# A mixture-of-experts kernel on one core: pair one-hots moved to VectorE, the fourth map behind the first projection, later loads and an earlier branch

## The chip, the cores and the metric

The kernel runs on one core of a Trainium2 chip. The metric is the device time of one execution in microseconds. Before the change it is 78.45 us, the median of three runs (78.19 to 79.42).

## The reference

`x` is (32, 64, 256) float32, `cond_1024` (32, 256), the router (8, 256), `w1` (8, 256, 1024), `w2` (8, 1024, 256).

```python
rates = relu(x) * 0.001
c = cond[:, None, :] + cumsum(rates, axis=1)
fl = floor(c)
spikes = (fl - concatenate([floor(cond)[:, None, :], fl[:, :-1, :]], axis=1)) / 0.001
x_flat = spikes.reshape(2048, 256)
top_v, top_i = top_k(softmax(x_flat @ router_w.T), 2)      # 8 experts
top_v = top_v / sum(top_v)
for k in range(2):
    eid, gate = top_i[:, k], top_v[:, k]
    pos = rank of the token among those of its expert, keep = pos < 640
    h = gelu(x_flat @ w1[eid]);  y = h @ w2[eid]
    out = out + y * gate * keep
return x + out.reshape(32, 64, 256)
```

Most rows of `spikes` are zero and give nothing; the rest have a few non-zero channels.

## The kernel before, in words

The kernel is written out by hand: five engine programs, each in order, tied by semaphores. Nothing schedules them; the order of the work is the order of the code.

**Up to the maps.** SP loads `x` in eight parts, two of the eight `w2` matrices (one per expert, 1 MB each), writes all of `x` to the output, then loads the other `w2` matrices (line 340). The last two, of experts 6 and 7, wait at line 339 for the landing of gather 0. TensorE, VectorE and ScalarE find the spikes, and compact the active tokens into 256 slots (ST = 2 tiles of 128). Router, top 2 and ranks follow; `pair_at` says which column a slot gets in each expert's list of pairs (slot, expert), and `ev_start` and `places` say where its events (one non-zero channel of one slot) stand.

**The maps.** Experts are taken in four couples (`d` = 0 to 3, experts 2d and 2d+1). For expert `e` and each of the two slot tiles, three 128 x 128 one-hot or step matrices are made: `from_start` (line 965) and `from_end` (line 966, in `spare_sb`) on VectorE, and the pair one-hot, `slot_map[:, t, e, 0:PAIRS]`. VectorE makes the pair one-hots of experts 0 and 7 (line 968), GpSimd those of 1 to 6 (`map_pairs`, line 432). TensorE multiplies them in `make_map(d)` (line 610, 8 matmuls) into the PSUM tile `MAP[d]`. From it VectorE makes the row numbers of `w1` in `make_indices(d)`: `nth`, `ev_base`, `nth_chan`, `w_index` (lines 976 to 982). ScalarE copies the map (`take_map`, line 762). GpSimd issues gather `d`, an indirect DMA of 128 rows of `w1` (line 440), 512 KB. Between maps TensorE runs `keep_warm` (line 478), matmuls whose results nobody reads.

**The experts.** `hidden(d)` (line 635) multiplies the gathered rows by the map; ScalarE applies the gelu in two halves (line 769); `project(d)` (line 651) multiplies by the two `w2` matrices. VectorE scales by the gate (`take_y`, line 989), and `combine(d)` (line 660) adds into the slots. `take_pairs` (line 621) turns `pair_info`, made by six gate instructions on VectorE (lines 1013 to 1018), into per-pair gates; it waits for `info_set2`, which the last of the six raises. TensorE's order is

```python
hidden(0); make_map(3); project(0); take_pairs(); hidden(1); hidden(2); project(1)
combine(0); hidden(3); project(2); combine(1); project(3); combine(2); combine(3)
```

`MAP[3]` and `Y[1]` share a PSUM bank, as do `MAP[2]` and `Y[0]`; the waits on `map_out` guard them.

**The end.** GpSimd gathers the slots' rows of `x` (line 458, two DMAs); VectorE adds them to the result (line 1059), and GpSimd scatters it to the output (line 466, two DMAs, semaphore `added`). A count of checks, `verdict` (line 1062), says whether the inputs fit this fast path. If they don't, all of it is done again by a slow branch under an `If` on TensorE, ScalarE, VectorE and SP (lines 685, 794, 1066, 349); with these inputs it is not entered. Each of the four waits for `added` and for the verdict ahead of its `If`. At the block's end (line 60) every engine drains and meets the others.

Of the kernel before, what the change touches and what calls it, by code (L numbers as in the profile page):

```python
# [11 lines left out]
ALU = mybir.AluOpType  # L12
# [13 lines left out]
def adaln_ffn_kernel(nc, x, cond, router_w, w1, w2, out):  # L26
    B, T, H = x.shape
    E, _, FFN = w1.shape
# [9 lines left out]
    ST = 2  # L38
# [5 lines left out]
    D = E // 2  # L44
# [15 lines left out]
    with ExitStack() as ctx:  # L60
# [272 lines left out]
        def _(sp):  # L333
# [3 lines left out]
            for e in range(E):  # L337
                if e == E - 2:
                    sp.wait_ge(w1_in[0], 16)
                sp.dma_start(w2_sb[:, e, :, :], w2[e].rearrange("(f p) c -> p f c", p=P)).then_inc(w2_in[e], 16)  # L340
                if e == 1:
                    for g in range(XG):
                        sp.wait_ge(x_in[g], 16)
                    sp.dma_start(out_tiles, x_sb[:, :, :]).then_inc(copied, 16)
            sp.wait_ge(copied, 16)
            sp.wait_ge(added, 16 * ST)

            sp.wait_ge(verdict_set, 1)
            with sp.If(sp.value_load(verdict[0:1, 0:1]) != P * NV):
                with sp.Fori(0, TILES) as j:  # L350
                    sp.wait_ge(g_rates, j + 1)
                    sp.dma_start(g_x[:, :], x_tiles[:, bass.ds(j, 1), :].rearrange("p a c -> p (a c)")).then_inc(gx_in, 16)
# [8 lines left out]
                sp.dma_start(out_tiles, g_acc[:, :, :]).then_inc(out_done, 16)  # L361
                sp.wait_ge(out_done, 16)

        @block.gpsimd
        def _(pool):
# [79 lines left out]
            pool.wait_ge(pair_at_set, 1)  # L445
            for e in range(1, 4):
                map_pairs(e)
            gather(0)
            map_pairs(4)
            map_pairs(5)  # L450
            gather(1)
            map_pairs(6)
            gather(2)
            gather(3)
            pool.wait_ge(rows_clear, 1)
# [18 lines left out]
        def _(pe):  # L474
# [126 lines left out]
            def make_map(d):  # L601

                n = 0
                for e in (2 * d, 2 * d + 1):
                    pe.wait_ge(maps_set, e + 1)
                    if 0 < e < E - 1:
                        pe.wait_ge(pairs_mapped, e)
                    for edge in (from_start, from_end):
# [54 lines left out]
            for d in range(D - 1):  # L663
                make_map(d)
                keep_warm(WARM[d])
            hidden(0)
            make_map(D - 1)
            project(0)
            take_pairs()
# [12 lines left out]

            pe.wait_ge(added, 16 * ST)
            pe.wait_ge(verdict_set, 1)
            with pe.If(pe.value_load(verdict[0:1, 0:1]) != P * NV):
                pe.sem_inc(y_mm, 1)
                for k in range(KC):
# [41 lines left out]
        def _(act):  # L729
# [61 lines left out]
            gelu(3)  # L791
            act.wait_ge(added, 16 * ST)
            act.wait_ge(verdict_set, 1)
            with act.If(act.value_load(verdict[0:1, 0:1]) != P * NV):
                act.sem_inc(h_act, 1)
                with act.Fori(0, TILES) as j:
# [10 lines left out]
        def _(dve):  # L807
# [155 lines left out]
            def make_maps(e):  # L963
                for t in range(ST):
                    v.tensor_scalar(from_start[:, t, e, :], place[:, :], ev_start[:, t, e:e + 1], None, ALU.is_ge)  # L965
                    ins = v.tensor_scalar(from_end[:, t, e, :], place[:, :], places[:, t, E + e:E + e + 1], -1.0, ALU.is_ge, ALU.mult)  # L966
                    if e in (0, E - 1):
                        ins = v.tensor_scalar(slot_map[:, t, e, 0:PAIRS], slot1[:, 0:PAIRS], pair_at[:, t, e:e + 1], None, ALU.is_equal)
# [21 lines left out]

            make_maps(0)
            make_maps(1)
            make_maps(2)
            v.tensor_tensor(out_index[:, :], token_no[:, :], unused[:, :], ALU.add).then_inc(index_set, 1)
            loose(v.tensor_tensor(top_sum[:, :], best[:, :, 0], best[:, :, 1], ALU.add))
            make_indices(0)
            loose(v.reciprocal(top_inv[:, :], top_sum[:, :]))
            make_maps(3)
            make_maps(4)
            dve.wait_ge(vec, steps[0])  # L1000
            loose(v.tensor_tensor(gate1[:, :], best[:, :, 0], top_inv[:, :], ALU.mult))
            loose(v.tensor_tensor(gate2[:, :], best[:, :, 1], top_inv[:, :], ALU.mult))
            make_indices(1)
            make_maps(5)
            make_maps(6)
            for k, (dst, gate) in enumerate(((gates_a, gate1), (gates_b, gate2))):
                loose(v.tensor_tensor(dst[:, :, :], kept[:, :, k * E:(k + 1) * E],
                                      gate[:, :].unsqueeze(2).to_broadcast([P, ST, E]), ALU.mult))
            make_indices(2)
            make_maps(7)  # L1010
            dve.wait_ge(vec, steps[0])

            link(v.tensor_tensor(gates[:, :, :], gates_a[:, :, :], gates_b[:, :, :], ALU.add))
# [4 lines left out]
            v.tensor_tensor(pair_info[:, :, 2, :], gates_r[:, :, :], pair_info[:, :, 1, :], ALU.subtract).then_inc(info_set2, 1)  # L1018
            make_indices(3)

# [42 lines left out]

            dve.wait_ge(added, 16 * ST)
            dve.wait_ge(verdict_set, 1)
            with dve.If(dve.value_load(verdict[0:1, 0:1]) != P * NV):
                dve.sem_inc(g_rates, 1)
                dve.sem_inc(y_add, 1)
# [105 lines left out]
```

## Time and profile before

| | |
|---|---|
| median of three runs | 78.45 us (78.19 to 79.42) |
| the profiled execution, its own time | 77.6 us |
| its span, first to last instruction | 75.8 us |
| outside the span | 1.8 us |
| mean granted TensorE clock | 0.912 |
| instructions | 1279 |
| DMA | 14.80 MB, mean 195 GB/s |

The profile shows one execution. Times in its rows are us from the span's start. PE is TensorE's matmul side, PEld its weight loads, DVE VectorE, ACT ScalarE, POOL GpSimd, SP SyncE; a q behind a name (PEldq, POOLq) is the engine's instruction queue, where waits, branches and drains stand. A row of the timeline has start, duration, engine, line, operation, output <- input, and in brackets the idle time before it with what ended it. Matmuls are pipelined and an fp32 matmul leaves two records, so a group's start to the next group's start is the time that it takes.

### The profile page before, as it was taken

Reading aid. Unit: us, or ns where it says so; the run is one execution under the profiler, and the core shown is the slowest. Engines: PE = TensorE matmul, PEld = TensorE weight load, DVE = VectorE, ACT = ScalarE, POOL = GpSimd, SP = SyncE. Lnnn points to the kernel's source line nnn. Section 1 sums busy time; section 2 is a strip of 40 time slices with the busy share of each in tenths; the row PEclk is TensorE's granted clock in tenths of the full one; section 3 lists DMA queues with packets and bytes.
Section 4 is the critical chain, followed back from the end, with each engine's and each line's share of the span. In section 5 each row is a group of like instructions: output and inputs, shape, how many; then the busy total and the mean of one; then the engine's idle time right before and its main releaser. Section 6 shows DMA issues by size and latency. Waiting matters only on the chain.

```text
span 75.8 us, 1279 instructions
## 1 busy us (share of the span) xinstructions
PE 55.1 (73%) x413; PEld 34.2 (45%) x414; DVE 37.3 (49%) x180; ACT 24.9 (33%) x59; POOL 24.6 (32%) x69
## 2 busy tenths in 40 slices
PE   4949999994998121994598997699999999920000
PEld 1304445541657011450486676676786656700000
DVE  0691688878974689999297007940400200250000
ACT  0798066677209999101044003260041000000000
POOL 5899300000060009959996582000000000027000
PEclk9999999999999995557999999999999999997555
DMA  0799999999999999912229999820000000001100
GB/s 4 193 312 357 370 383 344 339 386 388 367 381 352 359 348 351 323 50 37 119 77 342 395 338 389 306 70 0 4 9 0 0 0 0 0 0 69 40 9 0
DMA packets 13496, 14.80 MB, mean 195 GB/s; under 512 B 604, under 2 KB 12998, under 8 KB 13488
## 3 DMA queue, kind: packets, MB, share of 16 engines
q1 hardware_dynamic: 12608, 12.62, 50.4%
q0 software_dynamic: 768, 2.01, 7.2%
q10 hardware_dynamic: 112, 0.07, 0.5%
q8 instruction: 4, 0.07, 0.4%
q14 instruction: 4, 0.03, 0.1%
HBM read 12.95 MB, written 2.36 MB: 202 GB/s over the span
## 4 chain that ended last, share of the span: by engine, by line
PE 45%; POOL 20%; DMA 10%; issue 8%; DVE 5%; ACT 2%; POOLq 0%; DVEq 0%
PE bank L651 14%; DMA w_got<-in_L_ffn_w_dram,w_index 10%; PE bank L491 10%; POOL slot_map L432 9%; PE bank L542 5%; PE bank L635 5%; PE bank L660 5%; POOL w_got L440 3%; POOL out_dram L466 3%; PE bank L497 2%; POOL cum_seq L382 2%; PE bank L508 2%; ACT w_got L735 1%; PE bank L478 1%; POOL ident L376 1%
## 5 line engine op out<-in xcount | busy, mean ns | idle before, releaser
L651 PE MATMUL bank<-w_sb,spare_sb 128*64 128x256 f32 x128 | 14.7, 382 | 0.0
L651 PEld LDWEIGHTS bank<-w_sb,spare_sb 128*64 128x64 f32 x128 | 8.8, 137 | 4.7 <-issue 0.3
L432 POOL TENSOR_SCALAR slot_map<-slot,pair_at 128x128 bf16<-128x128 bf16 x12 | 7.8, 666 | 6.4 <-DVE pair_at L954 6.3
L466 POOL DMA_INDIRECT out_dram<-floors,out_index x2 | 2.0, 1013 | 22.1 <-DVE floors L1059 21.8
L635 PE MATMUL bank<-ev_pair,w_got 128*128 128x128 f32 x64 | 8.0, 278 | 1.2 <-DMA w_got<-in_L_ffn_w_dram,w_index 1.2
L769 ACT ACTIVATE spare_sb<-bank 128x512 f32<-128x512 f32 x8 | 4.7, 597 | 12.7 <-PE bank L635 12.7
L989 DVE TENSOR_SCALAR rate<-bank,pair_gate 128x256 f32<-128x256 f32 x4 | 1.9, 484 | 13.5 <-PE bank L651 13.4
L478 PE MATMUL bank<-ones_b 128*128 128x512 bf16 x18 | 7.7, 574 | 1.1 <-POOL ones_b L368 1.1
L491 PE MATMUL bank<-rate,cum_seq 128*128 128x512 f32 x16 | 8.4, 604 | 0.0
L635 PEld LDWEIGHTS bank<-ev_pair,w_got 128*128 128x128 f32 x64 | 7.5, 192 | 1.6 <-DMA w_got<-in_L_ffn_w_dram,w_index 1.4
L752 ACT ACTIVATE spikes<-bank 128x256 bf16<-128x256 f32 x16 | 6.0, 380 | 5.3 <-PE bank L508 5.2
L880 DVE TENSOR_SCALAR floors<-bank 128x512 bf16<-128x512 f32 x8 | 5.5, 691 | 3.6 <-PE bank L497 3.2
L610 PE MATMUL bank<-slot_map,from_start 128*128 128x138 bf16 x16 | 2.8, 267 | 4.2 <-POOL slot_map L432 2.2
L427 POOL TENSOR_SCALAR to_slot<-slot,slot_of 128x256 bf16<-128x256 bf16 x1 | 1.3, 1267 | 12.7 <-DVE slot_of L866 12.7
L440 POOL DMA_INDIRECT w_got<-in_L_ffn_w_dram,w_index x4 | 4.4, 1111 | 2.5 <-issue 1.3
L966 DVE TENSOR_SCALAR spare_sb<-place,places 128x128 bf16<-128x128 bf16 x16 | 4.5, 280 | 0.0
L965 DVE TENSOR_SCALAR from_start<-place,ev_start 128x128 bf16<-128x128 bf16 x16 | 4.5, 279 | 0.0
L542 PE MATMUL bank<-to_slot,spikes 128*128 128x256 bf16 x32 | 4.1, 275 | 0.4 <-DVE to_slot L872 0.4
L660 PE MATMUL bank<-rate,to_out 128*128 128x256 f32 x16 | 4.3, 398 | 0.0
L610 PEld LDWEIGHTS bank<-slot_map,from_start 128*128 128x128 bf16 x16 | 1.2, 108 | 6.6 <-DVE spare_sb L966 2.6
L735 ACT COPY w_got<-zero 128x1024 f32<-128x1024 f32 x4 | 4.0, 1043 | 0.0
L762 ACT COPY ev_pair<-bank 128x128 f32<-128x128 f32 x4 | 1.1, 266 | 8.2 <-DVE nth_chan L978 7.3
(172 smaller groups left out, 84.5 us busy)
## 6 DMA issues: line engine op xcount, KB each, us to landing
w_sb<-in_L_ffn_w_dram SPq DMA_DIRECT2D x8, 1024.0 KB, 12.0
x_sb<-in_x_dram SPq DMA_DIRECT2D x8, 256.0 KB, 4.6
out_dram<-x_sb SPq DMA_DIRECT2D x1, 2048.0 KB, 11.8
cond<-in_cond_dram ACTq DMA_DIRECT2D x2, 32.0 KB, 2.2
w_got<-in_L_ffn_w_dram,w_index POOLq DMA_INDIRECT x4, 6.0
cond<-in_cond_dram SPq DMA_DIRECT2D x1, 32.0 KB, 2.0
x_rows<-in_x_dram,out_index POOLq DMA_INDIRECT x2, 6.0
out_dram<-floors,out_index POOLq DMA_INDIRECT x2, 2.4
```

The source lines that it names most:

```text
L432: ins = g.tensor_scalar(slot_map[:, t, e, 0:PAIRS], slot1[:, 0:PAIRS], pair_at[:, t, e:e + 1], None, ALU.is_equal)
L440: g.indirect_dma_start(out=w1_got[:, d, :], out_offset=None, in_=w1_rows[:, :], in_offset=bass.IndirectOffsetOnAxis(ap=w1_index[:, d:d + 1 ...
L478: nc.tensor.matmul(bank[2][:, 0:4 * P], ones_b[:, :], ones_b[:, :].unsqueeze(1).to_broadcast([P, 4, P]), start=True, stop=True)
L491: nc.tensor.matmul(CUM[g % 4][:, 0:GW], cum_seq[:, :], rate[:, g % RING, :, :].rearrange("p j c -> p (j c)"), start=True, stop=False)
L542: mm = nc.tensor.matmul(slotsT_ps[k], spikes[:, j, k * P:(k + 1) * P], to_slot[:, j, :], start=(j == 0), stop=(j == TILES - 1))
L635: mm = nc.tensor.matmul(HID[d % 2][half][:, i * PAIRS:(i + 1) * PAIRS], w1_got[:, d, f * P:(f + 1) * P], ev_pair[:, d, :], start=True, sto ...
L651: mm = nc.tensor.matmul(Y[d % 2][at, :], hT[:, d % 2, f, at], w2_sb[:, 2 * d + side, f, :], start=(f == 0), stop=(f == FC - 1))
L660: nc.tensor.matmul(OUT[t], to_out[:, d, t * P:(t + 1) * P], y[:, d % 2, :], start=(d == 0), stop=(d == D - 1)).then_inc(combined, 1)
L735: nc.scalar.copy(w1_got[:, d, :], zero1[:, 0:1].to_broadcast([P, FFN])).then_inc(cleared, 1)
L752: nc.scalar.activation(spikes[:, j, 0:H], DIF[g % 3][:, i * H:(i + 1) * H], ACT.Copy, accum_out=count[:, j:j + 1]).then_inc(counted, 1)
L769: nc.scalar.activation(hT[:, d % 2, half * CH:(half + 1) * CH, :].rearrange("p f n -> p (f n)"), HID[d % 2][half][:, 0:CH * PAIRS], ACT.Ge ...
L880: v.tensor_scalar(floors[:, g % RING, :, :].rearrange("p j c -> p (j c)"), CUM[g % 4][:, 0:GW], 0.0, None, ALU.is_ge).then_inc(floored, 1)
```

## The change

Five edits: VectorE makes the pair one-hots of experts 0 to 5, and GpSimd those of 6 and 7, ahead of all its gathers. `make_map(3)` stands behind `project(0)`. The last two `w2` loads wait for all four gathers. VectorE's order around the maps is rewritten: `out_index` comes late, and the six gate instructions follow `make_indices(3)`. The four engines wait for `added` inside their `If`, and SP once more behind it.

```diff
             for e in range(E):
                 if e == E - 2:
-                    sp.wait_ge(w1_in[0], 16)
+                    for d in range(D):
+                        sp.wait_ge(w1_in[d], 16)
                 sp.dma_start(w2_sb[:, e, :, :], w2[e].rearrange("(f p) c -> p f c", p=P)).then_inc(w2_in[e], 16)
...
             sp.wait_ge(copied, 16)
-            sp.wait_ge(added, 16 * ST)
-
             sp.wait_ge(verdict_set, 1)
             with sp.If(sp.value_load(verdict[0:1, 0:1]) != P * NV):
+                sp.wait_ge(added, 16 * ST)
...
                 sp.wait_ge(out_done, 16)
+            sp.wait_ge(added, 16 * ST)
...
             pool.wait_ge(pair_at_set, 1)
-            for e in range(1, 4):
+            for e in range(E - 2, E):
                 map_pairs(e)
-            gather(0)
-            map_pairs(4)
-            map_pairs(5)
-            gather(1)
-            map_pairs(6)
-            gather(2)
-            gather(3)
+            for d in range(D):
+                gather(d)
...
                     pe.wait_ge(maps_set, e + 1)
-                    if 0 < e < E - 1:
-                        pe.wait_ge(pairs_mapped, e)
+                    if e >= E - 2:
+                        pe.wait_ge(pairs_mapped, e - (E - 2) + 1)
...
             hidden(0)
+            project(0)
             make_map(D - 1)
-            project(0)
             take_pairs()
...
-            pe.wait_ge(added, 16 * ST)
             pe.wait_ge(verdict_set, 1)
             with pe.If(pe.value_load(verdict[0:1, 0:1]) != P * NV):
+                pe.wait_ge(added, 16 * ST)
...
-                    if e in (0, E - 1):
+                    if e < E - 2:
                         ins = v.tensor_scalar(slot_map[:, t, e, 0:PAIRS], slot1[:, 0:PAIRS], pair_at[:, t, e:e + 1], None, ALU.is_equal)
...
             make_maps(0)
             make_maps(1)
+            loose(v.tensor_tensor(top_sum[:, :], best[:, :, 0], best[:, :, 1], ALU.add))
             make_maps(2)
-            v.tensor_tensor(out_index[:, :], token_no[:, :], unused[:, :], ALU.add).then_inc(index_set, 1)
-            loose(v.tensor_tensor(top_sum[:, :], best[:, :, 0], best[:, :, 1], ALU.add))
             make_indices(0)
+            make_maps(3)
             loose(v.reciprocal(top_inv[:, :], top_sum[:, :]))
-            make_maps(3)
             make_maps(4)
+            make_indices(1)
+            make_maps(5)
             dve.wait_ge(vec, steps[0])
             loose(v.tensor_tensor(gate1[:, :], best[:, :, 0], top_inv[:, :], ALU.mult))
             loose(v.tensor_tensor(gate2[:, :], best[:, :, 1], top_inv[:, :], ALU.mult))
-            make_indices(1)
-            make_maps(5)
             make_maps(6)
+            make_indices(2)
+            make_maps(7)
+            v.tensor_tensor(out_index[:, :], token_no[:, :], unused[:, :], ALU.add).then_inc(index_set, 1)
...
-            make_indices(2)
-            make_maps(7)
+            make_indices(3)
             dve.wait_ge(vec, steps[0])
...
             link(v.tensor_tensor(gates[:, :, :], gates_a[:, :, :], gates_b[:, :, :], ALU.add))
...
             v.tensor_tensor(pair_info[:, :, 2, :], gates_r[:, :, :], pair_info[:, :, 1, :], ALU.subtract).then_inc(info_set2, 1)
-            make_indices(3)
...
-            dve.wait_ge(added, 16 * ST)
             dve.wait_ge(verdict_set, 1)
             with dve.If(dve.value_load(verdict[0:1, 0:1]) != P * NV):
+                dve.wait_ge(added, 16 * ST)
```

ScalarE's wait for `added` moves in the same way. Lines of the changed kernel are 4 lower in TensorE's and VectorE's part (L610 is L606, L651 is L647, L976 is L972), and differ a little more further on.

TensorE's queue from hidden(0) to take_pairs, before (w_got are the gathered rows, ev_pair the map, slot_map and from_start or spare_sb the one-hots):

```order
L635 MATMUL bank<-ev_pair,w_got 128x128 [waits map_out,w1_in0]
L635 MATMUL bank<-ev_pair,w_got 128x128 x7
L610 MATMUL bank<-slot_map,from_start 128x138 [waits pairs_mapped,maps_set]
...
L610 MATMUL bank<-slot_map,spare_sb 128x138 x2
L651 MATMUL bank<-w_sb,spare_sb 64x256 [waits w2_in0,h_done,map_out]
...
L651 MATMUL bank<-w_sb,spare_sb 64x256 x7
L621 MATMUL bank<-pair_info,slot_map 128x4 [waits info_set2]
```

and after:

```order
L631 MATMUL bank<-ev_pair,w_got 128x128 [waits map_out,w1_in0]
L631 MATMUL bank<-ev_pair,w_got 128x128 x7
L647 MATMUL bank<-w_sb,spare_sb 64x256 [waits w2_in0,h_done,map_out]
...
L647 MATMUL bank<-w_sb,spare_sb 64x256 x7
L606 MATMUL bank<-slot_map,from_start 128x138 [waits pairs_mapped,maps_set]
...
L606 MATMUL bank<-slot_map,spare_sb 128x138 x2
L617 MATMUL bank<-pair_info,slot_map 128x4 [waits info_set2]
```

The map's eight matmuls (L610, now L606) have moved from ahead of the projection to between it and take_pairs.

VectorE's queue around `make_indices(3)` (nth to w_index) and the gate instructions (gates and pair_info), before:

```order
L968 TENSOR_SCALAR slot_map<-slot,pair_at 128x128
L1013 TENSOR_TENSOR gates<-gates_a,gates_b 128x16 [waits vec]
L1014 CAST pair_info<-gates 128x2x8 [waits vec]
...
L1018 TENSOR_TENSOR pair_info<-gates_r,pair_info 128x2x8
L976 TENSOR_SCALAR nth<-bank,part 128x1 [waits mapped]
...
L982 TENSOR_SCALAR w_index<-ev_chan,ev_base 128x1 [waits vec,info_out]
L1022 COPY pairs<-bank 128x16 [waits pair_mm]
```

and after:

```order
L1006 TENSOR_TENSOR gates_b<-kept,gate 128x16
L972 TENSOR_SCALAR nth<-bank,part 128x1 [waits mapped]
...
L978 TENSOR_SCALAR w_index<-ev_chan,ev_base 128x1 [waits vec,info_out]
L1010 TENSOR_TENSOR gates<-gates_a,gates_b 128x16 [waits vec]
L1011 CAST pair_info<-gates 128x2x8 [waits vec]
...
L1015 TENSOR_TENSOR pair_info<-gates_r,pair_info 128x2x8
L1018 COPY pairs<-bank 128x16 [waits pair_mm]
```

The six gate instructions stood ahead of the index's wait for `mapped`, and now stand behind it.

GpSimd's queue from the wait for `pair_at` to the last gather, before:

```order
L432 TENSOR_SCALAR slot_map<-slot,pair_at 128x128 [waits pair_at_set]
L432 TENSOR_SCALAR slot_map<-slot,pair_at 128x128 x5
L440 DMA w_got<-in_L_ffn_w_dram,w_index 128x1024 [waits indexed,cleared]
L432 TENSOR_SCALAR slot_map<-slot,pair_at 128x128 x4
L440 DMA w_got<-in_L_ffn_w_dram,w_index 128x1024 [waits indexed,cleared]
L432 TENSOR_SCALAR slot_map<-slot,pair_at 128x128 x2
L440 DMA w_got<-in_L_ffn_w_dram,w_index 128x1024 [waits indexed,cleared] x2
L458 DMA x_rows<-in_x_dram,out_index 128x256 [waits index_set,rows_clear]
```

and after:

```order
L433 TENSOR_SCALAR slot_map<-slot,pair_at 128x128 [waits pair_at_set]
L433 TENSOR_SCALAR slot_map<-slot,pair_at 128x128 x3
L441 DMA w_got<-in_L_ffn_w_dram,w_index 128x1024 [waits indexed,cleared] x4
L454 DMA x_rows<-in_x_dram,out_index 128x256 [waits index_set,rows_clear]
L454 DMA x_rows<-in_x_dram,out_index 128x256
```

Twelve one-hots among the gathers have become four ahead of them.

## Rows read from the trace of the kernel before

**Rows 1.** The page, the chain that ended last, share of the span by engine.

```profile
PE 45%; POOL 20%; DMA 10%; issue 8%; DVE 5%; ACT 2%; POOLq 0%; DVEq 0%
```

**Rows 2.** Records of lines 685, 60 and 1062: duration min/median/max in ns, start.

```profile
L685 PEldq TENSOR_LOAD <-verdict x1: 487/487/487, 71.4 to 71.4; - x1
L685 PEldq COMPARE_BRANCH  x1: 3497/3497/3497, 71.9 to 71.9; - x1
...
L60 POOLq DRAIN  x1: 718/718/718, 71.5 to 71.5; - x1
...
L60 PEldq DRAIN  x1: 73/73/73, 75.5 to 75.5; - x1
...
L1062 DVE CAST verdict<-fine_all x1: 142/142/142, 67.2 to 67.2; 1x1 int32<-1x1 f32 x1
```

**Rows 3.** Timeline of TensorE: start us, duration us, engine, line, operation.

```profile
37.74 1.97 PE L635 MATMUL bank<-ev_pair,w_got 128*128 128x128 f32 x16
39.98 0.28 PE L610 MATMUL bank<-slot_map,from_start 128*128 128x138 bf16 x2 [0.28 <-POOL slot_map L432]
...
40.55 3.67 PE L651 MATMUL bank<-w_sb,spare_sb 128*64 128x256 f32 x32
44.16 0.58 PE L621 MATMUL bank<-pair_info,slot_map 128*128 128x4 bf16 x16
44.75 2.05 PE L635 MATMUL bank<-ev_pair,w_got 128*128 128x128 f32 x16
48.00 2.05 PE L635 MATMUL bank<-ev_pair,w_got 128*128 128x128 f32 x16 [1.20 <-DMA w_got<-in_L_ffn_w_dram,w_index]
```

**Rows 4.** Waits, whole span: us in total, times, longest us.

```profile
PEld bank L660 <- issue: 1.2, 3, 0.4
```

**Rows 5.** Timeline of VectorE, first map instruction to index 0.

```profile
28.86 0.34 DVE L965 TENSOR_SCALAR from_start<-place,ev_start 128x128 bf16<-128x128 bf16 x1
...
31.23 0.15 DVE L994 TENSOR_TENSOR out_index<-token_no,unused 128x2 int32<-128x2 f32 x1
...
31.48 0.21 DVE L976 TENSOR_SCALAR nth<-bank,part 128x1 f32<-128x1 f32 x1
...
32.06 0.21 DVE L982 TENSOR_SCALAR w_index<-ev_chan,ev_base 128x1 int32<-128x1 f32 x1
32.19 0.16 DVE L997 RECIPROCAL top_inv<-top_sum 128x2 f32<-128x2 f32 x1
```

**Rows 6.** Timeline of GpSimd, gather 0 and gather 3.

```profile
33.31 1.24 POOL L440 DMA_INDIRECT w_got<-in_L_ffn_w_dram,w_index  x1 [0.94 <-issue]
...
42.31 0.99 POOL L440 DMA_INDIRECT w_got<-in_L_ffn_w_dram,w_index  x1 [1.21 <-DVE w_index L982]
```

**Rows 7.** Timeline of VectorE, gate instructions and index 3.

```profile
39.56 0.16 DVE L1013 TENSOR_TENSOR gates<-gates_a,gates_b 128x16 f32<-128x16 f32 x1
...
40.54 0.17 DVE L1018 TENSOR_TENSOR pair_info<-gates_r,pair_info 128x16 bf16<-128x16 f32 x1
40.66 0.22 DVE L976 TENSOR_SCALAR nth<-bank,part 128x1 f32<-128x1 f32 x1
...
41.25 0.21 DVE L982 TENSOR_SCALAR w_index<-ev_chan,ev_base 128x1 int32<-128x1 f32 x1
```

**Rows 8.** Tiles w_got (gathers, first row) and w_sb (w2 loads): issue to landing.

```profile
DMA to landing us min/median/max: 4.3/6.0/7.6
...
DMA to landing us min/median/max: 7.6/12.0/14.3
```

**Rows 9.** Stretches: us, busy us of each engine, granted clock, DMA share, GB/s.

```profile
31.00:35.00 4.00, 3.96 (x17) 1.69 (x15) 3.86 (x28) 0.53 (x2) 3.00 (x5) 0.50 0.36 118
...
38.00:44.00 6.00, 5.72 (x56) 4.21 (x54) 3.22 (x21) 1.73 (x4) 4.27 (x6) 1.00 0.80 277
...
39.50:50.00 10.50, 9.02 (x92) 6.94 (x91) 5.59 (x31) 2.54 (x5) 4.44 (x5) 1.00 0.93 334
...
42.00:43.00 1.00, 1.00 (x14) 0.64 (x12) 0.00 (x0) 0.00 (x0) 0.69 (x1) 1.00 1.06 411
```

More of the change, by code:

```diff
@@ L791, in _ @@
             gelu(3)
-            act.wait_ge(added, 16 * ST)
             act.wait_ge(verdict_set, 1)
             with act.If(act.value_load(verdict[0:1, 0:1]) != P * NV):
+                act.wait_ge(added, 16 * ST)
                 act.sem_inc(h_act, 1)
@@ L1002, in _ @@
             loose(v.tensor_tensor(gate2[:, :], best[:, :, 1], top_inv[:, :], ALU.mult))
-            make_indices(1)
-            make_maps(5)
             make_maps(6)
+            make_indices(2)
+            make_maps(7)
+            v.tensor_tensor(out_index[:, :], token_no[:, :], unused[:, :], ALU.add).then_inc(index_set, 1)
+            dve.wait_ge(vec, steps[0])
             for k, (dst, gate) in enumerate(((gates_a, gate1), (gates_b, gate2))):
```

## Prediction

> **What bounds the kernel now.** I read the page's chain first: TensorE holds 45% of the span in the chain that ended last, GpSimd 20%, DMA 10% [rows 1]. So no engine bounds it all through, and the change touches two places; I read each in the view that shows its waits.
>
> The first place is the end. Line 685 is TensorE's test of the verdict. In the queue's own records its load of the verdict starts at 71.4, after the wait for the output scatters, and its compare-and-branch then takes 3,497 ns, until 75.4. GpSimd is through its drain at 71.5 + 0.72 = 72.2; TensorE drains at 75.5 and the span ends at 75.8 [rows 2]. So the last 3.3 us are one branch of one engine, begun only when the output has landed. The verdict itself is ready at 67.4, when VectorE's cast of it is done; the branch needs nothing later.
>
> The second place is the middle, TensorE in order of time: hidden(0) at 37.74 when gather 0 has landed, the fourth map at 39.98, project(0) at 40.55, take_pairs at 44.16, hidden(1) at 44.75, and hidden(2) at 48.00 after an idle 1.20 for gather 2 [rows 3]. From 48.00 to the last combine the waits show nothing on TensorE but issue gaps of at most 0.4 us, ahead of the combines [rows 4]: what starts hidden(2) later by a microsecond ends the kernel later by as much.
>
> **The change, part by part.** Terms are shifts against the profiled execution (span 75.8, time 77.6); the median shown is 78.45.
>
> *Pair one-hots.* GpSimd gives up eight instructions and VectorE takes them: 270 queued rows for 262. Before, 14 map instructions run from 28.86 to 31.23 on VectorE, 0.169 each, and two small ones bring nth(0) to 31.48 [rows 5]. Now 18 of them and one small one (0.08) stand ahead of nth(0): 28.86 + 18 x 0.169 + 0.08 = 31.98, so +0.50; TensorE's second half of map 0 is done by then and adds nothing. From nth to the end of w_index is 0.79 (31.48 to 32.27), so index 0 is out at 32.77.
>
> *Gather 0.* Before, GpSimd was held by one-hots until 32.37 (0.94 before the issue) and issued gather 0 at 33.31. Gather 3, where only the index was waited for, began 0.85 after it (41.46 to 42.31) [rows 6, 7]. Now the index alone counts: 32.77 + 0.85 to 1.04 = 33.6 to 33.8, +0.3 to +0.5; I take +0.40. The landing follows unchanged, for w2 loads are out of the way in both. hidden(0) starts at 37.74 + 0.40 = 38.14. That GpSimd is free sooner gains nothing for gather 0: VectorE is now the later one.
>
> *Gathers 1 and 2.* Before they were issued at 37.3 and 40.0. VectorE now does index 0 (0.71), experts 3 and 4 (12 x 0.169) and a small one: nth(1) at 34.8, index 1 at 35.6. Then expert 5 (1.01), two small ones (0.17) and expert 6 (0.68): index 2 at 38.2. So the gathers go at about 36.5 and 39.1. The last two w2 loads no longer run beside them, so the 4.3 us of the uncontended gather 0 [rows 8] serve: both have landed by 43.4, before TensorE asks. The 1.27 us hole before hidden(2) (48.00 - 44.75 - 1.98 of work; 1.20 of it shown as a wait) goes, unless something else fills it.
>
> *The fourth map behind project(0).* hidden(0) takes 1.98 and project(0), ready since its first activation, follows at once: from hidden(0) to project(0) is 1.98 in place of 2.81. Then project(0) takes 3.61 (40.55 to 44.16), and only then comes the map, which issues in 0.57 (39.98 to 40.55). This is where I expect a new wait. VectorE's index 3 waits for that map, and the change puts the six gate instructions, whose last one releases take_pairs, behind index 3; before they stood ahead of it and ran while TensorE was busy. The price by rows: map start to nth is 0.68 (39.98 to 40.66); nth to the slot after w_index is 0.59 + 0.13 = 0.72; the six gate instructions take 1.15 (39.56 to 40.71) [rows 3, 5, 7]; 0.06 for the signal. So take_pairs comes 0.68 + 0.72 + 1.15 + 0.06 = 2.61 after the start of the map, where TensorE is free after 0.57: a stall of 2.04. Queued behind take_pairs are hidden(1), hidden(2) and all the rest; ScalarE and VectorE wait with them.
>
> In sum: 38.14 + 1.98 + 3.61 + 2.61 = 46.34 for take_pairs (44.16 before), + 0.59 for hidden(1), + 1.98 for hidden(2): 48.91 against 48.00. **Middle: +0.91**. The stall eats the hole of 1.27 and the 0.83 won before project(0).
>
> *The last two loads behind all gathers.* Index 3 is out at 38.14 + 1.98 + 3.61 + 0.68 + 0.80 = 45.21, gather 3 goes at 46.1 and lands 4.3 later, 50.4; hidden(3) wants it at about 55.5. SP waits for all four before the two loads. By the 334 GB/s of the mixed stretch [rows 9] 2.1 MB take 6.3 us, with some 2 us before the first byte: about 58.7. project(3) wants them at 61.1 + 0.9 = 62.0. Cost 0 with 3.3 us of cover. The bounds are the landing times: 4.3 to 7.6 for a gather, 7.6 to 14.3 for a load [rows 8], so the loads land between 58.0 and 68 and cost 0 to 6; I take 0, because the slow ends come from transfers that shared the engines. The x-row gathers move behind gather 3 (landed by about 56, wanted at 67), at no cost. So does the late out_index.
>
> *Early branch.* TensorE now waits for the verdict alone. With the middle's shift the verdict is there at 68.3; load 0.49 and branch 3.50 end at 72.3, while the scatters land at 71.4 + 0.9 = 72.3. Then GpSimd's branch, its drain of 0.72, and the barrier (75.5 to 75.8, 0.25) bring the span's end to 73.4. Against 75.8 + 0.9 that is **-3.35**. TensorE has 0.7 us to spare; if the branch is slower beside the scatters it costs only what exceeds that. Lower bound none (the engines can't end before the scatters), upper bound +3.3, if the branch cannot run there at all.
>
> Sum: +0.91 - 3.35 = -2.4, so 75.2 beside the profiled 77.6, and 76.0 beside the median 78.45, which is what I state. About 2% of the time (1.6 us, so 76.9) is what can be told from no change.
>
> *A rule that speaks against it.* Gather 0 is issued in 1.24 us while VectorE is busy 3.86 of 4.00 us, gather 3 in 0.99 while VectorE is idle [rows 6, 9]; a contention, if it is one, costs 0.25 and stood before too. The Trainium skill ("SBUF — State Buffer", section "SBUF: two separate sides") says that a VectorE instruction in a two-port mode locks GpSimd out of the port by which it writes DMA descriptors, and that such a DMA can take five times as long. By that rule gather 0, now issued beside the six-instruction experts, might need some 5 us to issue, and the sum would be about +1.3 in place of -2.4. The trace has that overlap and shows a quarter of a microsecond.
>
> **Rivals.**
> *A. The stall is covered, the middle gains.* If the map and the gate chain cost TensorE nothing beyond its 0.57, hidden(2) starts at 48.91 - 2.04 = 46.87 and the time is 76.0 - 2.0 = 74.0. For it: this is what remains if VectorE's chain overlaps more than the rows show. Against it: each link is an in-order queue with a semaphore, and VectorE has nothing left to do but wait by then.
> *B. TensorE's clock comes back late.* The granted clock is 0.50, the 1.2 GHz level, throughout 31 to 35, where TensorE was busy 3.96 of 4.00, and 1.00 from 38 on [rows 9]. In that stretch the second expert of map 1 now waits for VectorE, leaving a gap of some 0.4 us. If the clock then stays low through hidden(0), 1.98 of work becomes 3.96: 78.0. This ends on the other side once more than 2.4 us are lost: 4.8 us at the low level after 38.1, into project(0). Through all of project(0) it loses 5.6: 81.6.
> *C. The last w2 loads are late.* project(3) would wait. Loads landing after 64.4 (62.0 + 2.4) eat the whole gain; with a gather of 7.6 and loads of 12, which is the median, they land at 65.7: 76.0 + 3.7 = 79.7. For it: 12.0 is the median landing. Against it: those loads queued behind each other and 2 MB of output.
> *D. The branch does not get cheaper,* because TensorE can't prepare its continuation beside the scatters: 79.4.
> *E. Descriptor writing is locked out* as the rule above has it: +3.7, 79.7.
>
> **How the numbers follow.** Forecast (75.2 to 76.8 by itself): 0.68. A 0.08, B 0.11 (0.04 of it beyond 4.8 us), C 0.06, D 0.04, E 0.03. The range 74.6 to 78.2 takes in half of A, the first step of B, and leaves out C, D and E. Faster by over 2% comes from the forecast's lower nine tenths and A: 0.68. Slower by over 2% (80.0) from the far end of B and the worse half of C and E: 0.07. Within 2%: 0.25.
>
> **What would show it.** TensorE's branch of 3.5 us starting near 68, with GpSimd's drain last; hidden(0) near 38.1; project(0) directly behind hidden(0); an idle of about 2 us before take_pairs that is put down to VectorE's last gate instruction; hidden(2) without a wait for a gather, near 48.9; the w2 loads landed before project(3). I am wrong if take_pairs follows the map without a wait, if project(3) waits for w_sb, if the clock is 0.50 after 38, or if the branch still stands behind the scatters.

## The result, and the profile after

The changed kernel takes 82.68 us in the median of ten runs (81.47 to 83.97); the kernel before, in ten runs beside them, 78.47 (77.39 to 80.21). The ratio is 1.050, with a 95% interval of 1.042 to 1.057: slower, where 76.0 was forecast. Ratios given with an interval leave out the executions that are over 1.5% above the fastest of their kernel; medians take in all. The profiled execution took 81.5 us, with a span of 79.5 us against 75.8, and a mean granted clock of 0.871 against 0.912.

TensorE in order of time, as [rows 3]:

```profile
40.61 3.79 PE L631 MATMUL bank<-ev_pair,w_got 128*128 128x128 f32 x16 [3.49 <-DMA w_got<-in_L_ffn_w_dram,w_index]
44.33 4.14 PE L647 MATMUL bank<-w_sb,spare_sb 128*64 128x256 f32 x32
48.40 0.29 PE L606 MATMUL bank<-slot_map,from_start 128*128 128x138 bf16 x2
...
51.01 0.58 PE L617 MATMUL bank<-pair_info,slot_map 128*128 128x4 bf16 x16 [1.95 <-DVE pair_info L1015]
51.44 5.45 PE L631 MATMUL bank<-ev_pair,w_got 128*128 128x128 f32 x32
```

hidden(0) begins at 40.61 (37.74 before, 38.14 forecast), after 3.49 us of idle time. It takes 3.72 us to the next start, where it took 1.98. The fourth map and take_pairs are 2.61 us apart, with an idle time of 1.95 put down to VectorE's last gate instruction (L1015). hidden(1) and hidden(2) follow each other without a wait, and take 5.38 us for the two; project(1) begins at 56.82, where it began at 49.98 before.

The index and the gathers, as [rows 5, 6], from the timelines of VectorE and GpSimd:

```profile
32.53 0.21 DVE L978 TENSOR_SCALAR w_index<-ev_chan,ev_base 128x1 int32<-128x1 f32 x1
```

```profile
36.19 1.24 POOL L441 DMA_INDIRECT w_got<-in_L_ffn_w_dram,w_index  x1 [5.01 <-DVE w_index L978]
37.74 1.01 POOL L441 DMA_INDIRECT w_got<-in_L_ffn_w_dram,w_index  x1 [0.31 <-issue]
39.05 0.99 POOL L441 DMA_INDIRECT w_got<-in_L_ffn_w_dram,w_index  x1 [0.30 <-issue]
50.74 0.99 POOL L441 DMA_INDIRECT w_got<-in_L_ffn_w_dram,w_index  x1 [10.70 <-DVE w_index L978]
```

Index 0 is ready at 32.74, 0.03 from the forecast. Gather 0 is issued only at 36.19, 3.45 us later. The idle time in brackets names the index as its releaser, and so hides the stall: subtract the index's end from the start of the issue. Gather 3 waited twice as long, and is issued 0.85 after its index (49.89), as before. So it is not the wait as such.

The clock, by stretches (columns as in [rows 9]):

```profile
36.00:38.00 2.00, 0.63 (x5) 0.29 (x5) 1.91 (x15) 0.18 (x1) 1.50 (x2) 1.00 0.00 0
38.00:40.00 2.00, 0.00 (x0) 0.00 (x0) 0.92 (x8) 0.09 (x1) 1.70 (x2) 0.62 0.69 162
40.00:42.00 2.00, 1.39 (x6) 1.39 (x7) 0.00 (x0) 0.00 (x0) 0.05 (x1) 0.50 0.78 258
42.00:44.00 2.00, 2.00 (x12) 2.00 (x10) 0.00 (x0) 0.60 (x1) 0.00 (x0) 0.50 0.41 162
...
52.00:54.00 2.00, 2.00 (x13) 2.00 (x12) 1.81 (x8) 0.40 (x1) 1.66 (x2) 0.53 0.65 166
```

TensorE works 0.63 of 2 us in 36 to 38 and nothing in 38 to 40; the granted clock falls to 0.50, the 1.2 GHz level, and stays there through hidden(0). After the stall of 48.97 to 51.01 it falls again, at 52 to 54.

The tail, as [rows 2]:

```profile
L680 PEldq COMPARE_BRANCH  x1: 3657/3657/3657, 74.8 to 74.8; - x1
```

```profile
L60 POOLq COMPARE_BRANCH  x1: 38/38/38, 78.4 to 78.4; - x1
...
L60 POOLq DRAIN  x1: 718/718/718, 78.6 to 78.6; - x1
```

TensorE's branch runs from 74.8 to 78.5 beside the scatters, which have landed at 78.4, and the span ends at 79.5, 1.1 us after them (4.4 before). The branch's record is 3.66 us long, 3.50 before.

### The profile page after: what moved, and what is told of

It is laid out like the page before. It is cut to its first block, busy times and chain, and to the rows that moved or that the text cites. A ratio compares the mean times of both kernels' runs of the same rounds, so it can differ in the third digit from the quotient of the medians.

```text
span 79.5 us, 1275 instructions
## 1 busy us (share of the span) xinstructions
PE 58.4 (73%) x413; PEld 37.6 (47%) x414; DVE 38.0 (48%) x188; ACT 25.0 (31%) x59; POOL 19.4 (24%) x61
## 4 chain that ended last, share of the span: by engine, by line
PE 57%; DVE 13%; issue 8%; ACT 8%; DMA 6%; POOL 3%; ACTq 2%; POOLq 0%; DVEq 0%
PE bank L647 19%; PE bank L631 14%; PE bank L487 9%; DMA w_got<-in_L_ffn_w_dram,w_index 6%; PE bank L538 5%; PE bank L656 5%; ACT w_got L731 4%; POOL out_dram L462 3%; PE bank L493 2%; PE bank L504 2%; ACT L731 2%; DVE slot_map L964 1%; DVE from_start L961 1%; DVE spare_sb L962 1%; ACTq L727 1%
## 5 line engine op out<-in xcount | busy, mean ns | idle before, releaser
L647 PE MATMUL bank<-w_sb,spare_sb 128*64 128x256 f32 x128 | 15.2, 391 | 0.0
L631 PE MATMUL bank<-ev_pair,w_got 128*128 128x128 f32 x64 | 11.2, 352 | 3.5 <-DMA w_got<-in_L_ffn_w_dram,w_index 3.5
L631 PEld LDWEIGHTS bank<-ev_pair,w_got 128*128 128x128 f32 x64 | 10.7, 262 | 3.9 <-DMA w_got<-in_L_ffn_w_dram,w_index 3.8
L647 PEld LDWEIGHTS bank<-w_sb,spare_sb 128*64 128x64 f32 x128 | 9.0, 141 | 5.1 <-issue 0.9
L972 DVE TENSOR_SCALAR nth<-bank,part 128x1 f32<-128x1 f32 x4 | 0.9, 232 | 10.2 <-PE bank L606 10.2
L606 PE MATMUL bank<-slot_map,from_start 128*128 128x138 bf16 x16 | 2.8, 269 | 3.5 <-DVE slot_map L964 3.5
L433 POOL TENSOR_SCALAR slot_map<-slot,pair_at 128x128 bf16<-128x128 bf16 x4 | 2.7, 690 | 6.3 <-DVE pair_at L950 6.3
```

Source lines behind the costliest of these rows:

```text
L631: mm = nc.tensor.matmul(HID[d % 2][half][:, i * PAIRS:(i + 1) * PAIRS], w1_got[:, d, f * P:(f + 1) * P], ev_pair[:, d, :], start=True, sto ...
L647: mm = nc.tensor.matmul(Y[d % 2][at, :], hT[:, d % 2, f, at], w2_sb[:, 2 * d + side, f, :], start=(f == 0), stop=(f == FC - 1))
```

## The experiments

Chips differ, so each median is set beside that of the kernel before in the same session: 77.54 for experiments 1 to 4, 78.57 for 5, 6, 9 and 10, 79.15 for 7, 8, 11 and 12. Experiments 3, 4, 6, 7 and 8 are one execution each: they show where a start falls, not what it is worth in the median.

**1. The early branch alone**, in the kernel before (the same edit on four engines; TensorE's is shown):

```diff
-            pe.wait_ge(added, 16 * ST)
             pe.wait_ge(verdict_set, 1)
             with pe.If(pe.value_load(verdict[0:1, 0:1]) != P * NV):
+                pe.wait_ge(added, 16 * ST)
```

> The kernel before with the early branch alone. Theory (the branch is hidden behind the scatters): the whole 3.35 us of the sum, span 75.8 - 3.35 = 72.4, time 75.1 against 78.5, TensorE's compare-and-branch of about 3.5 us starts near 68 and GpSimd's drain is the last before the barrier. Rival (the changed kernel's tail is short for another reason, for instance because its end meets other traffic): span stays near 75.8, or loses under 1.5 us.

75.82 against 77.54, ratio 0.972 (0.957 to 0.987). In its profile:

```profile
L684 PEldq COMPARE_BRANCH  x1: 3397/3397/3397, 70.5 to 70.5; - x1
```

```profile
L60 POOLq COMPARE_BRANCH  x1: 38/38/38, 73.9 to 73.9; - x1
...
L60 POOLq DRAIN  x1: 718/718/718, 74.1 to 74.1; - x1
```

The branch ends at 73.9, when the scatters have landed, and the span ends at 75.0, 1.1 us later: the 3.3 us are gone from the tail, as in the changed kernel. The medians differ by 1.7 us, and the ratio stands for 2.2; its interval only just reaches 3.35 (0.957). All four executions (74.52 to 76.73) lie below the eight of the kernel before (from 76.86). This profile also had the clock at 0.50 through hidden(0), and GpSimd's one-hots began at 30.04 in place of 28.48. The mechanism is shown, the full size in the median isn't.

**2. The gate instructions first**, in the changed kernel:

```diff
-            make_indices(3)
             dve.wait_ge(vec, steps[0])
             link(v.tensor_tensor(gates[:, :, :], gates_a[:, :, :], gates_b[:, :, :], ALU.add))
...
             v.tensor_tensor(pair_info[:, :, 2, :], gates_r[:, :, :], pair_info[:, :, 1, :], ALU.subtract).then_inc(info_set2, 1)
+            make_indices(3)
```

> The changed kernel with the six gate instructions back ahead of make_indices(3). Theory (take_pairs waits 1.95 us for them, and the pause brings the low clock at 52 to 56): the idle before take_pairs goes and the clock stays at 1.00 from 46 on, so 2.0 us of stall and some 1.3 us of slow matmuls go: span 79.5 - 3.3 = 76.2, time about 79.4. Rival (the stall alone, the clock falls anyway because of what came before): span 77.5, time 80.7. Rival (another wait takes its place): no change.

79.98 against 77.54, a median 3.1% above, where the changed kernel's is 5.4% above; the span is 77.9 against 79.5. TensorE:

```profile
50.17 0.28 PE L606 MATMUL bank<-slot_map,spare_sb 128*128 128x138 bf16 x2
50.29 0.57 PE L617 MATMUL bank<-pair_info,slot_map 128*128 128x4 bf16 x16
50.72 3.82 PE L631 MATMUL bank<-ev_pair,w_got 128*128 128x128 f32 x32
```

The wait ahead of take_pairs is gone, and hidden(1) and hidden(2) take 3.74 to the next group's start, not 5.38. Both parts of the 3.3 us went as expected; in this execution GpSimd's one-hots began at 29.84, 1.4 us later than in the changed kernel's, which hides part of it in the span.

**3. VectorE idle while gather 0 is prepared**, in the changed kernel:

```diff
-            for d in range(D):
+            gather(0)
+            g.memset(idle_tile[:, :], 0.0).then_inc(gathered, 1)
+            for d in range(1, D):
                 gather(d)
...
             make_indices(0)
+            dve.wait_ge(gathered, 1)
             make_maps(3)
```

> The changed kernel, in which VectorE waits after index 0 until GpSimd has issued gather 0 (a one-column memset behind the gather on GpSimd raises the semaphore). The question is the 3.45 us between index 0 (32.74) and the start of the issue of gather 0 (36.19). Theory L (VectorE's back-to-back bf16 instructions lock GpSimd out of a shared port while it prepares the gather): with VectorE idle the issue starts 0.85 to 0.95 after the index, near 33.7. Theory W (GpSimd has been waiting and has to bring its DMA code back in): it starts near 36.2 as before, with VectorE idle for 3.5 us. The time itself is not of interest, as VectorE's later work is delayed.

The span was 78.4 us. VectorE's index 0, and GpSimd:

```profile
33.81 0.21 DVE L982 TENSOR_SCALAR w_index<-ev_chan,ev_base 128x1 int32<-128x1 f32 x1
```

```profile
37.41 1.24 POOL L443 DMA_INDIRECT w_got<-in_L_ffn_w_dram,w_index  x1 [4.94 <-issue]
```

The index is out at 34.02, VectorE does nothing from then to 38.80, and gather 0 still comes 3.39 us later. The port lockout (rival E, theory L) is not the cause. Its issue takes 1.24 us here too, beside an idle VectorE, so the quarter of a microsecond that the prediction put down to a possible contention isn't VectorE's either.

**4. GpSimd kept busy until the index is there**, in the changed kernel:

```diff
+            for i in range(3):
+                g.tensor_scalar(idle_tile[:, i, :], slot1[:, 0:PAIRS], pair_at[:, 0, i:i + 1], None, ALU.is_equal)
             for d in range(D):
                 gather(d)
```

> The changed kernel with three more 128x128 one-hots on GpSimd, written to a spare tile that nobody reads, between its own four and gather 0, so that GpSimd works until about 33.2 and doesn't wait for index 0. Theory W (what costs 3.45 us is coming out of a wait): gather 0 starts about 0.95 after the last of them, near 34.1, and the span falls by 2 us or more, the more so since TensorE's clock stays up: 75.5 to 77.5. Theory L (VectorE's instructions lock GpSimd out): gather 0 starts near 36.2 or later, span 79.5 or more.

```profile
31.25 1.92 POOL L451 TENSOR_SCALAR idle_tile<-slot,pair_at 128x128 bf16<-128x128 bf16 x3
33.90 1.28 POOL L442 DMA_INDIRECT w_got<-in_L_ffn_w_dram,w_index  x1 [0.73 <-issue]
```

Gather 0 is issued at 33.90, 0.73 after the last one-hot and 1.04 after the index (32.86), with VectorE as busy as ever; span 76.5. That fits theory W, but also another: three more instructions stand ahead of the gather. In the kernels with a late gather the trace has one packet of an instruction queue (q14) between 33 and 36 us and none between 9 and 12; in the kernel before and in this one it is the other way round. The row of the changed kernel's stretch 33 to 36:

```profile
q14 instruction: 1, 0.01, 1.1%
```

**5. Three tiny instructions ahead of gather 0**, which leave the wait in place:

```diff
+            for i in range(3):
+                g.memset(idle_tile[:, i:i + 1], 0.0)
             for d in range(D):
                 gather(d)
```

> The changed kernel with three one-column memsets on GpSimd (to a spare tile, 0.1 us each) between its four one-hots and gather 0. GpSimd is then done near 31.4 and waits for index 0 (32.7) just as in the changed kernel. Theory W (what costs 3.4 us is coming out of a wait for the first DMA): gather 0 still starts near 36.2, no change of the time. Theory A (three more instructions in the queue move the point where GpSimd's instruction stream is fetched: the kernels with a late gather show an 8 KB packet of the instruction queue about 1.5 us after index 0, the others show it near 10 us): gather 0 starts near 33.7, TensorE's clock stays up for more of hidden(0), span 2 to 4 us less than the changed kernel's 79.5.

```profile
31.18 0.15 POOL L451 MEMSET idle_tile<- 128x1 f32 x3
33.83 1.28 POOL L442 DMA_INDIRECT w_got<-in_L_ffn_w_dram,w_index  x1 [2.50 <-issue]
```

GpSimd waits from 31.3 for the index (32.79), and issues gather 0 at 33.83, 1.04 after it. Theory W falls. The packet of the instruction queue stands between 9 and 12 us again, 20 us before the memsets run:

```profile
q14 instruction: 1, 0.01, 0.6%
```

TensorE in this execution:

```profile
38.31 2.05 PE L634 MATMUL bank<-ev_pair,w_got 128*128 128x128 f32 x16 [1.14 <-DMA w_got<-in_L_ffn_w_dram,w_index]
40.29 3.67 PE L650 MATMUL bank<-w_sb,spare_sb 128*64 128x256 f32 x32
43.90 0.29 PE L609 MATMUL bank<-slot_map,from_start 128*128 128x138 bf16 x2
...
46.50 0.58 PE L620 MATMUL bank<-pair_info,slot_map 128*128 128x4 bf16 x16 [1.95 <-DVE pair_info L1018]
46.94 3.82 PE L634 MATMUL bank<-ev_pair,w_got 128*128 128x128 f32 x32
```

This is the prediction's sum to within 0.2 us: 38.14, 46.34 for take_pairs, 48.91 for hidden(2) (here half way through the last group, 46.94 + 3.74 / 2 = 48.8), and a span of 73.2 against 73.4; the execution took 75.13 against the 75.2 forecast beside the profile. But it is the fastest of four: the others took 78.4 to 79.0, so the median is 78.43 against 78.57. Their mean clocks (0.884 to 0.906, against 0.909) don't account for all of it, as the one at 0.906 took 78.47. Three memsets, and nothing else, take the changed kernel from 5.4% above the kernel before, by the medians, to level; but even without the stall of gather 0 the median is not the 3% below it that was forecast.

**6. The same memsets behind the gathers:**

```diff
             for d in range(D):
                 gather(d)
+            for i in range(3):
+                g.memset(idle_tile[:, i:i + 1], 0.0)
```

> The same three memsets, but behind the last gather. Theory W: gather 0 near 36.2. Theory A in the form that the place of gather 0 in the stream decides: near 36.2 too, since nothing ahead of it has changed. Theory A in the form that the whole length of GpSimd's program decides (its code is laid out from its end, or a block is fetched only when it is long enough): gather 0 near 33.7, as with the memsets ahead.

```profile
36.03 1.24 POOL L442 DMA_INDIRECT w_got<-in_L_ffn_w_dram,w_index  x1 [4.84 <-DVE w_index L981]
```

Late again, 3.28 us after the index (32.75); span 79.1. What stands ahead of gather 0 decides, not the program's length.

**7. The one-hot split alone**, in the kernel before:

```diff
-            for e in range(1, 4):
+            for e in range(E - 2, E):
                 map_pairs(e)
-            gather(0)
-            map_pairs(4)
-            map_pairs(5)
-            gather(1)
-            map_pairs(6)
-            gather(2)
-            gather(3)
+            for d in range(D):
+                gather(d)
...
-                    if e in (0, E - 1):
+                    if e < E - 2:
```

(TensorE's wait for GpSimd's one-hots changes with it, as in the changed kernel.)

> The kernel before with the one-hot split alone: VectorE makes those of experts 0 to 5, GpSimd those of 6 and 7 and all four gathers behind them; TensorE's order, VectorE's other work, the loads and the tail are as before. Theory A (four GpSimd instructions ahead of gather 0 in place of six put its instruction at a fetch): the issue of gather 0 starts about 3.4 us after index 0, and no 8 KB packet of the instruction queue is seen near 10 us but one near 34; span 79 to 80. Rival (the late gather needs one of the other edits): it starts about 1.0 us after index 0.

```profile
36.21 1.26 POOL L440 DMA_INDIRECT w_got<-in_L_ffn_w_dram,w_index  x1 [5.00 <-DVE w_index L977]
```

Index 0 is out at 32.83, the gather at 36.21, 3.38 later; span 79.0. This edit alone brings the stall, in the kernel before's own order.

**8. TensorE kept busy while gather 0 is late**, in the changed kernel:

```diff
-    WARM = (3, 3, 1)
+    WARM = (3, 3, 14)
```

> The changed kernel with 14 idle matmuls (ones times ones, read by nobody) between map 2 and hidden(0) in place of 1, about 3.5 us of them, so that TensorE is not idle while gather 0 is late. Theory (the low clock through hidden(0) and the start of project(0) comes from the 3.5 us idle ahead of it): the granted clock stays 1.00 from 36 on, hidden(0) takes 2.0 in place of 3.7 and project(0) 3.6 in place of 4.1, so the stretch from hidden(0) to the fourth map shrinks by 2.2 us; the stall before take_pairs stays at 1.95. Rival (the clock falls whatever TensorE does there): no change of hidden(0).

```profile
36.78 3.19 PE L474 MATMUL bank<-ones_b 128*128 128x512 bf16 x14
40.62 2.05 PE L631 MATMUL bank<-ev_pair,w_got 128*128 128x128 f32 x16 [0.66 <-DMA w_got<-in_L_ffn_w_dram,w_index]
42.60 3.67 PE L647 MATMUL bank<-w_sb,spare_sb 128*64 128x256 f32 x32
```

```profile
38.00:40.00 2.00, 1.97 (x10) 0.69 (x7) 0.97 (x8) 0.14 (x1) 1.69 (x2) 1.00 0.69 164
40.00:42.00 2.00, 1.38 (x12) 1.38 (x13) 0.00 (x0) 0.18 (x1) 0.10 (x1) 1.00 0.71 252
```

hidden(0) begins at the same time and takes 1.98, project(0) 3.61; the granted clock is 1.00 throughout 36 to 44. hidden(0) to the fourth map is 5.59 us (7.79 in the changed kernel): the 2.2 us were the clock's. That the idle time ahead brought it down fits, but it rests on this one execution, and long idle time is not the only thing the low clock comes with: the profiles of experiments 4, 10 and 11 have it in hidden(0) behind 0.9 to 1.2 us of idle time, and those of 1 and 9 behind none. The stall before take_pairs is still 1.95, but the clock did not fall behind it either, and the span is 76.0, 3.5 us less.

**9. The early branch and the late loads**, in the kernel before, with all else as it was:

```diff
                 if e == E - 2:
-                    sp.wait_ge(w1_in[0], 16)
+                    for d in range(D):
+                        sp.wait_ge(w1_in[d], 16)
```

> The kernel before with the early branch and the last two w2 loads behind all gathers; the one-hots, the maps and the gate instructions stay as they were. Theory (the loads behind the gathers remove the wait of 1.20 us before hidden(2), at no cost to project(3)): span 75.8 - 3.35 - 1.2 = 71.2, time about 74.0, with hidden(2) directly behind hidden(1). Rival (the loads come too late for project(3)): TensorE waits for w_sb before project(3), time 75 or more. Rival (gather 2 is late by itself): the wait before hidden(2) stays at about 1 us.

74.70 against 78.57, ratio 0.946 (0.933 to 0.960). All four executions (73.71 to 76.15) lie below the seven of the kernel before (from 77.41). TensorE's hidden groups:

```profile
37.76 3.00 PE L636 MATMUL bank<-ev_pair,w_got 128*128 128x128 f32 x16
...
45.75 3.82 PE L636 MATMUL bank<-ev_pair,w_got 128*128 128x128 f32 x32
```

hidden(1) and hidden(2) stand as one group without a wait, and project(3) waits for nothing. The span is 72.0, though the clock was low in part of hidden(0) (3.00 in place of 1.97).

**10. Both causes taken away from the changed kernel:** the memsets of 5 and the gate order of 2 together.

> The changed kernel with the three memsets ahead of gather 0 and the six gate instructions ahead of make_indices(3). If both causes are found (late gather 0 with the low clock behind it; take_pairs waiting for the gates, again with the low clock), little is left against the plan: hidden(0) near 38.1, take_pairs directly behind the map, hidden(2) near 46.9, span 72 to 73, time about 74.5 to 76. If the low clock falls into hidden(0) for a reason of its own, 2 us more. If theory W holds, nothing is gained against the changed kernel with the gates first (about 80).

75.71 against 78.57, lowest 73.54. Little is left against the plan; the profiled execution had the low clock in hidden(0), which began after 1.23 us idle.

**11. The same, with the map back ahead of project(0):**

```diff
-            project(0)
             make_map(D - 1)
+            project(0)
```

> The changed kernel with the three memsets ahead of gather 0, the gate instructions ahead of make_indices(3), and the fourth map back ahead of project(0). Theory (with both causes gone, the map's place is worth next to nothing, since its 0.57 us are issued either way and only the gap of 0.27 us before it counts): span and time within 0.5 us of the kernel with the first two alone (lowest 73.5, median 75.7). Rival (the map behind project(0) is what gains, 0.8 us): 0.8 us slower than that.

74.80 against 79.15, lowest 73.55. The lowest times are equal, so the map's place is worth nothing that these runs can show; the medians, 0.9 apart and from different sessions, lean to the map's old place.

**12. The kernel of 9 with more idle matmuls:**

```diff
-    WARM = (3, 3, 1)
+    WARM = (3, 5, 2)
```

> The kernel before with the early branch and the loads behind the gathers, and more idle matmuls: 5 behind map 1 and 2 behind map 2 in place of 3 and 1, to fill TensorE's idle time between 35 and 38. Theory (the clock falls at 38 to 42 in some executions because of that idle time): the slow executions of the kernel without them (median 74.7, lowest 73.7) become rarer, median near 73.9, at a cost of up to 0.3 us in hidden(0). Rival (the extra matmuls only delay hidden(0)): median 75.

73.80 (72.81 to 74.31) against 79.15, ratio 0.949 (0.937 to 0.961). The clock was 1.00 from 36 to 44 in the profile, and the six times lie within 1.5 us, those of 9 within 2.4. The ratio is that of 9, so the gain from the matmuls isn't told apart. It beats the kernel before by 5%, and the changed kernel by more.

## Why the prediction was wrong

The step that failed is the term *Gather 0*: "Now the index alone counts: 32.77 + 0.85 to 1.04 = 33.6 to 33.8". The index was right (32.74), the 0.85 to 1.04 wasn't: 3.45. I took the delay from two gathers whose place in GpSimd's queue I held to be of no account, and the edit that took one-hots from ahead of the gather changed just that place. The range took in no such thing. The second step that failed is that the sum took TensorE's clock to be at its high level from hidden(0) on, with only rival B against it: it was at 0.50 through hidden(0) and again behind the stall, which cost 3.6 us together (1.74, 0.46 and 1.42 in the table below).

The prediction also read gather 0 as held by the one-hots before, 0.94 behind them. The runs don't bear that out: in the kernel before and in the seven others with an early gather, gather 0 starts 1.04 us after its index; in experiment 4 it does so though a one-hot ends 0.31 after the index.

From hidden(0) to project(1), against the forecast (50.89 and 56.82, 5.93 us late):

| term | forecast | measured | difference |
|---|---|---|---|
| hidden(0) starts | 38.14 | 40.61 | +2.47 |
| hidden(0) | 1.98 | 3.72 | +1.74 |
| project(0) | 3.61 | 4.07 | +0.46 |
| fourth map to take_pairs | 2.61 | 2.61 | 0 |
| take_pairs | 0.59 | 0.43 | -0.16 |
| hidden(1) and (2) | 3.96 | 5.38 | +1.42 |

Point by point:

- *The stall before take_pairs.* Right: 1.95 us idle for VectorE's last gate instruction, the 2.61 as summed. What it brought besides, the low clock behind it (up to 1.42 us), wasn't in the sum; experiment 2 gives it back with the stall. In experiments 3, 5 and 8 the same stall stood without a fall of the clock. The clock fell behind it only in those executions whose hidden(0) had also run at 0.50 (the changed kernel, experiments 4 and 6); what ties the two wasn't tried.
- *The clock, rival B.* It was priced (3.96 for hidden(0); 3.72 was measured), at a chance of 0.11, but tied to a gap of 0.4 us that did no harm: the clock came back at 35, as before. It then fell in the idle time in front of the late gather, in each of the four profiles with a late gather and neither a pause of VectorE nor more idle matmuls (the changed kernel, experiments 2, 6 and 7). I treated a late gather and a low clock as two rivals, though they came together. The chance was too low in any case: of the seven other builds with an early gather, five profiles (experiments 1, 4, 9, 10, 11) have the low clock in hidden(0).
- *Rival E* gave the right place, but 3.7 us where 2.5 were lost (3.45 in place of 0.9 to 1.04), and a mechanism that two things exclude: the issue itself took 1.24 us, as before, and in experiment 3 the gather is as late with VectorE idle. The rule that it came from, in the Trainium skill ("SBUF — State Buffer", section "SBUF: two separate sides"), needs a VectorE instruction at work, and so doesn't account for this stall.
- *The early branch.* Right: -3.3 in the profile's tail (1.1 us from landing to the end, where 4.4 stood), the branch at 3.66 in place of 3.50, and covered. One thing it had not foreseen: in the twelve profiles with the early branch, the branch takes 3.30 to 4.04 us and ends within 0.1 us of the landing of the last scatter in every one. The scatters land 2.3 to 2.9 and 3.3 us after their issue; in the two profiles with the late branch it is 2.3 and 2.5. So the last scatter lands up to 0.6 us later than with the late branch, 0.2 in the changed kernel; whether either holds up the other isn't shown.
- *The loads.* Right: landed by 64, wanted at 67.9; no wait of project(3). Rival C did not come.
- *Gathers 1 and 2* were out 1.2 and 0.0 us later than forecast, behind gather 0, and both had landed when asked for; the hole before hidden(2) went.

So of +5.93 over the plan, 2.47 is the late gather, 2.2 the clock that it cost, and 1.42 the clock behind the stall, less 0.16 at take_pairs; with the forecast's +0.91 - 3.35 and a rest of 0.2, the later landing of the scatter, this is 79.5 - 75.8 = +3.7. The low clock that stands behind the stall of the gather is counted as its cost here; experiment 8 supports that, with one execution.

What the stall of the gather is: shown is that it hangs on how many instructions stand ahead of gather 0 (4 one-hots: the issue 3.3 to 3.5 us after the index in six builds; 6, or 4 and three of either size: 1.04 us in eight), that it is not VectorE's doing and not the length of the wait, and that one packet of instruction fetch moves from 10 us to within it. In all six late builds that packet comes 1.1 to 1.6 us after the index and 1.9 to 2.4 us ahead of the issue, so it comes only when the wait is over. That GpSimd stands still because its next instructions have not been fetched is the reading that fits all of this; that the packet is GpSimd's own, the trace does not say. The Trainium skill ("Runtime: NRT & Kernel Launch", section "Instruction fetch mechanics") says that each engine's instruction stream is fetched in blocks, mostly hidden; by this reading it was hidden in eight builds here and not in six. Why the fetch is early in some builds wasn't tried.

## What to carry to other kernels

When an edit takes instructions off an engine, compare the start of the instruction behind them with the end of what it waits for, not with the idle time that the profile names: 3.4 us, 2.4 more than in the other builds, stood here under the name of a semaphore long raised. A stall in front of TensorE can be paid twice, once as idle time and once in a low clock behind it (2.47 and 2.2 us here), so a rival that makes it late has to carry the clock's price too. And move one thing at a time: the two parts of this change that gain (the early branch and the late loads) make the kernel 5% faster by themselves.

## What had not been expected

- Three one-column memsets, 0.15 us together, brought gather 0 forward by 2.4 us (36.19 to 33.83), with nothing else changed.
- TensorE's branch of 3.5 us costs next to nothing beside the scatters, and yet its end is within 0.1 us of their landing in all twelve profiles that have it there.
- Executions of one kernel spread by 2 to 4 us (75.13 to 79.04 in experiment 5). The low clock can be one part; another is that GpSimd's pair one-hots begin 1.3 to 1.6 us later in the profiles of experiments 1, 2, 3 and 10, with the clock at 1.00 up to 24 us in them as in the changed kernel's. Where that comes from is open. The kernel of experiment 12 stays within 1.5 us.
